# Attention scores from two float32r parts, with even and odd heads in the two halves of the array

## The edit

The split is into two parts in float32r, not three in bfloat16, so that four products of parts fill 32 rows. One row of zeros times minus one follows for the scores of the maximum, or two rows of the maximum's parts from row 33 on for the scores of the exponential. Even heads have rows 0 to 34, odd heads rows 64 to 98 of the stacks, which hold 8 slots of 512 float32 in each partition where they held 16 of 512 bfloat16. On TensorE the scores of two heads for the exponential are issued one after the other, then those for the maximum. Layer 0's mask is added by two matmuls of 64 columns on 64 rows for each head, where it was one of 128 columns on 128 rows. In layer 0 the other work of a quad moves to the middle of the next one. GpSimd does two operations for a split, where it did four. The stacks of one group take 8 DMAs of 64 KB (6 of 96 KB before), the maxima 4 (3 before).

```diff
+def stacked_rows(stack, j, g, end):
+
+    low = HALF * (j % 2)
+    return stack[low:low + end, 2 * g + j // 2, :].bitcast(F32R)
+
+
+def stack_parts(sp, stacks, scratch, g, stacked):
+
+    for which, stack in enumerate(stacks):
+        for half in range(2):
+            heads = (g * HG + 2 * half) * S
+            for i in range(PARTS):
+                low = HALF * half + i * SLAB
+                first, step = (i, 0) if which == 0 else (0, P * S)
+                src = bass.AP(scratch.tensor, (which * PARTS + first) * P * S + heads, [[step, PARTS], [H * S, D], [1, 2 * S]])
+                sp.dma_start(stack[low:low + SLAB, 2 * g:2 * g + 2, :].rearrange("p h t -> p (h t)"), src).then_inc(stacked, 16)
+
+
+def stack_max(sp, stack, rowmaxT, g, max_rows):
+
+    for half in range(2):
+        for i in range(PARTS):
+            row = HALF * half + MAXROW + i
+            src = (2 * i + half) * 2 * TT
+            sp.dma_start(stack[row:row + 1, 2 * g:2 * g + 2, :].rearrange("p h (t q) -> p (h t) q", q=P),
+                         rowmaxT[src:src + 2 * TT, :]).then_inc(max_rows, 16)
...
@@ def split(b, n, which) of layer 0; layer 1 alike
-                nc.gpsimd.tensor_scalar(parts[:, 0, :], f[:, :], 1.0, 0.0, ALU.mult, ALU.add).then_inc(split_step, 1)
-                pool.wait_ge(split_step, value(base + 1))
-                nc.gpsimd.tensor_tensor(f[:, :], f[:, :], parts[:, 0, :], ALU.subtract).then_inc(split_step, 1)
-                pool.wait_ge(split_step, value(base + 2))
-                held(pool, b)
-                nc.gpsimd.tensor_scalar(parts[:, 1, :], f[:, :], 1.0, 0.0, ALU.mult, ALU.add).then_inc(split_step, 1)
-                pool.wait_ge(split_step, value(base + 3))
-                nc.gpsimd.tensor_tensor(parts[:, 2, :], f[:, :], parts[:, 1, :], ALU.subtract).then_inc(split_step, 1)
+                nc.gpsimd.tensor_copy(parts[:, 0, :].bitcast(F32R), f[:, :]).then_inc(split_step, 1)
+                pool.wait_ge(split_step, value(4 * b + 2 * which + 1))
+                nc.gpsimd.tensor_tensor(parts[:, 1, :], f[:, :], parts[:, 0, :], ALU.subtract).then_inc(split_step, 1)
...
@@ scores_for_max, layer 0
-                nc.tensor.matmul(bank[:, 0:keys(t)], q_stack[n % 2][0:MAXROW, h, t * P:(t + 1) * P],
-                                 k_stack[n % 2][0:MAXROW, h, 0:keys(t)], start=True, stop=True).then_inc(s_mm, 1)
+                q, k = (stacked_rows(stacks[n % 2], j, g, ZEROROW + 1) for stacks in (q_stack, k_stack))
+                nc.tensor.matmul(bank[:, 0:keys(t)], q[:, t * P:(t + 1) * P], k[:, 0:keys(t)], start=True, stop=True).then_inc(s_mm, 1)
...
+            def scores_for_exp(b, n, g, t, pair):
+
+                banks = []
+                for j in pair:
+                    bank, taken = bank_of((g * TT + t) * HG + j)
+                    banks.append(st_bank[bank])
+                    if t == 0 and j == 0:
+                        pe.wait_ge(max_rows, value(16 * MAX_DMAS * (b * G + g + 1)))
+                    if n > 0 or taken > 0:
+                        pe.wait_ge(exp_done, value(UNITS * b + taken))
+                    q, k = (stacked_rows(stacks[n % 2], j, g, MAXROW + PARTS) for stacks in (q_stack, k_stack))
+                    nc.tensor.matmul(banks[-1][:, first(t):S], k[:, t * P:(t + 1) * P], q[:, first(t):S], start=True, stop=False)
+                for queries in range(2):
+                    for j, bank in zip(pair, banks):
+                        rows = slice(HALF * (j % 2), HALF * (j % 2 + 1))
+                        c0 = first(t) + HALF * queries
+                        last = nc.tensor.matmul(bank[:, c0:c0 + HALF], m["mask_rows_k"][rows, 1 + queries - j % 2, :], ident_bf[rows, rows],
+                                                start=False, stop=queries == 1)
+                        if queries == 1:
+                            last.then_inc(st_mm, 1)
...
@@ layer_one, tensor
-                nc.tensor.matmul(bank[:, :], k_stack[b % 2][:, h_, t * P:(t + 1) * P],
-                                 q_stack[b % 2][:, h_, :], start=True, stop=True).then_inc(t_mm, 1)
+                q, k = (stacked_rows(stacks[b % 2], j, g, MAXROW + PARTS) for stacks in (q_stack, k_stack))
+                nc.tensor.matmul(bank[:, :], k[:, t * P:(t + 1) * P], q, start=True, stop=True).then_inc(t_mm, 1)
...
-                    if e is not None:
-                        scores_for_exp(e, j)
-                    if a is not None:
-                        scores_for_max(a, j)
+                    for j in pair:
+                        if e is not None:
+                            scores_for_exp(e, j)
+                    for j in pair:
+                        if a is not None:
+                            scores_for_max(a, j)
...
-        dram["scratch"] = nc.dram_tensor("scratch", [2, PARTS, P, S], BF16, kind="Internal").ap()
+        dram["scratch"] = nc.dram_tensor("scratch", [2, PARTS, P, S], F32, kind="Internal").ap()
...
-        m["q_stack"] = [mem.sb(f"q_stack{i}", [P, H, S], BF16) for i in range(2)]
-        m["k_stack"] = [mem.sb(f"k_stack{i}", [P, H, S], BF16) for i in range(2)]
+        m["q_stack"] = [mem.sb(f"q_stack{i}", [P, H // 2, S]) for i in range(2)]
+        m["k_stack"] = [mem.sb(f"k_stack{i}", [P, H // 2, S]) for i in range(2)]
```

More of the change, by code:

```diff
@@ L24 @@
 BF16 = mybir.dt.bfloat16
+F32R = mybir.dt.float32r
 U32 = mybir.dt.uint32
@@ L38 @@
 VW = 32
-PARTS = 3
-STACK = PARTS * PARTS * D
-MAXROW = 96
+PARTS = 2
+HALF = P // 2
+SLAB = PARTS * D
+ZEROROW = PARTS * SLAB
+MAXROW = ZEROROW + 1
+STACK_DMAS = 8
+MAX_DMAS = 2 * PARTS
 SCALE = float(D) ** -0.5
-MINUS_ONES = -(1.0 + 0xBF80 * 2.0 ** -23)
 MASKED = -1e30
@@ L141, in load_constants, with fill @@
         set_ = ctx.enter_context(nc.semaphore("constants_set"))
-        q_cleared = ctx.enter_context(nc.semaphore("q_stacks_cleared"))
-        k_cleared = [ctx.enter_context(nc.semaphore(f"k_stack{i}_cleared")) for i in range(2)]
+        filled = ctx.enter_context(nc.semaphore("stacks_filled"))
         block = ctx.enter_context(nc.Block())
-        def zero(eng, stack, cleared):
-            eng.memset(stack[P // 2:P, :, :].rearrange("p h t -> p (h t)").bitcast(U32), 0).then_inc(cleared, 1)
+        def fill(eng, stack, constant):
+            eng.memset(stack[:, :, :].rearrange("p h t -> p (h t)"), constant).then_inc(filled, 1)
         @block.gpsimd
@@ L177, in _ @@
             pool.wait_ge(set_, 15)
-            zero(nc.gpsimd, m["k_stack"][1], k_cleared[1])
-            for i in range(2):
-                zero(nc.gpsimd, m["q_stack"][i], q_cleared)
+            fill(nc.gpsimd, m["k_stack"][1], -1.0)
+            fill(nc.gpsimd, m["q_stack"][1], 0.0)
         @block.vector
         def _(dve):
[L186 to L190, removed]
+            fill(nc.vector, m["k_stack"][0], -1.0)
+            fill(nc.vector, m["q_stack"][0], 0.0)
+            nc.vector.memset(m["rowmax_parts"][:, :], 0.0).then_inc(filled, 1)
         @block.sync
@@ L357, in stack @@
                     sp.wait_ge(st_mm, value(UNITS * (b - 2) + TT * HG * (g + 1)))
[L358 to L367, removed]
+                stack_parts(sp, (q_stack[n % 2], k_stack[n % 2]), scratch, g, stacked[g])
             def max_out(b, n, g):
                 sp.wait_ge(rowmaxT_ready, value(b * G + g + 1))
[L372 to L375, removed]
+                stack_max(sp, q_stack[n % 2], rowmaxT, g, max_rows)
             def body(i, n):
@@ L466, in split_max @@
                     pool.wait_ge(rowmaxT_mm, value(b * G + g))
[L467 to L476, removed]
+                nc.gpsimd.tensor_copy(high.bitcast(F32R), src).then_inc(rowmax_step, 1)
+                pool.wait_ge(rowmax_step, value(done + 1))
+                nc.gpsimd.tensor_tensor(low, src, high, ALU.subtract).then_inc(rowmax_step, 1)
             def body(i, n):
@@ L567, in use_misc @@
                 if kind == "max":
-                    pe.wait_ge(rowmax_step, value(4 * (b * G + k + 1)))
+                    pe.wait_ge(rowmax_step, value(2 * (b * G + k + 1)))
                     held(pe, b)
-                    nc.tensor.transpose(misc_bf[0:PARTS * HG * TT, 0:P],
-                                        rowmax_parts[:, :, :].rearrange("p a n -> p (a n)"), ident_bf[:, :]
-                                        ).then_inc(rowmaxT_mm, 1)
+                    nc.tensor.transpose(misc[:, 0:P], rowmax_parts[:, :], ident[:, :]).then_inc(rowmaxT_mm, 1)
                 if kind == "out":
@@ L593, in body @@
                     g, t = divmod(quad, TT)
-                    for j in range(HG):
-                        if j == HG // 2:
+                    for pair in ((0, 1), (2, 3)):
+                        if pair[0]:
                             if quad and r["e"]:
@@ L599, in body @@
                                 probs_v(i - 1, n - 1, QUADS - 1)
+                            if quad and (use := misc_use(quad - 1, i, r)):
+                                if before := previous_use(quad - 1, i, n):
```

(73 more changed lines are left out.)

69 lines of the change are left out of this document (29 added, 40 removed).

## What the kernel has to compute

```python
# layer 0: x = x + attn(layernorm(x)); causal
w = jnp.einsum('bhnd,bhmd->bhnm', q, k) * jax.lax.rsqrt(float(D))
w = jnp.where(mask > 0, w, NEG)
w = jax.nn.softmax(w, axis=-1)
attn = jnp.einsum('bhnm,bhmd->bhnd', w, v)
...
# x = x + top-2 of 8 experts (128 -> 512 -> 128, gelu)
# layer 1: x = x + attn(layernorm(x)); no mask
scores = jnp.einsum('bhtd,bhsd->bhts', q, k) / jnp.sqrt(jnp.asarray(HD, x.dtype))
probs = jax.nn.softmax(scores, axis=-1)
attn = jnp.einsum('bhts,bhsd->bhtd', probs, v)
...
# x = x + fp4 feed-forward (128 -> 352, silu gate, -> 128), weights and activations in blocks of 16
```

## Baseline

| | |
|---|---|
| median of 3 runs | 2449.83 us (2446.97 to 2451.63) |
| the profiled execution | 2453.75 us, span 2452.0 us |
| PE busy | 2087.7 us (85%), 13794 matmuls |
| DVE busy | 1659.1 us (68%) |
| ACT busy | 1379.5 us (56%) |
| POOL busy | 1020.8 us (42%) |

### Its profile

The page is one execution under the profiler, slowest core; times in us unless marked ns, Lnnn a source line. Parts: engine busy times, 40 slices in busy tenths (PEclk is TensorE's granted clock), DMA queues, the critical chain, the costliest instruction groups (busy, mean ns, idle before and its releaser), DMA issues. The chain is left out here.

```text
span 2452.0 us, 45148 instructions
## 1 busy us (share of the span) xinstructions
PE 2087.7 (85%) x13794; PEld 1111.7 (45%) x13794; DVE 1659.1 (68%) x4906; ACT 1379.5 (56%) x3057; POOL 1020.8 (42%) x1681
## 2 busy tenths in 40 slices
PE   2999999999996455699974999999999999999984
PEld 1345555555553444699961333333333333333333
DVE  3877788888882745111213888888888888888854
ACT  0466666666665001344430777677777777777772
POOL 5332333333311777100016556556555565664222
PEclk9799999999998555899985999999999999999996
DMA  5222221222210111444432221122211212211100
GB/s 167 69 82 68 67 87 60 84 76 75 84 54 19 39 46 56 122 143 141 144 98 69 73 73 52 53 66 66 61 55 59 63 55 61 65 58 45 57 6 13
DMA packets 154206, 173.61 MB, mean 71 GB/s; under 512 B 38440, under 2 KB 122096, under 8 KB 153840
## 3 DMA queue, kind: packets, MB, share of 16 engines
q1 hardware_dynamic: 144320, 153.33, 20.8%
q0 software_dynamic: 8192, 16.79, 2.3%
q10 hardware_dynamic: 1456, 0.60, 0.1%
HBM read 119.78 MB, written 49.28 MB: 69 GB/s over the span
## 5 line engine op out<-in xcount | busy, mean ns | idle before, releaser
L2094 DVE TENSOR_REDUCE l_rowmax<-bank 128x1 f32<-128x512 f32 x1024 | 643.1, 682 | 109.9 <-PE bank L1862 108.5
L2003 ACT ACTIVATE l_probs<-bank 128x512 f32<-128x512 f32 x1024 | 549.3, 606 | 136.3 <-PE bank L1872 136.0
L702 DVE CUSTOM_DVE_ANT_0 bank<-bank,mask_rows_q 128x512 f32<-128x512 f32 (+3 forms) x1024 | 478.3, 518 | 141.9 <-PE bank L518 135.9
L621 ACT ACTIVATE l_probs<-bank 128x512 f32<-128x512 f32 (+3 forms) x1024 | 402.8, 440 | 228.7 <-PE bank L534 219.3
L1862 PE MATMUL bank<-k_stack,q_stack 96*128 96x512 bf16 x1024 | 396.2, 389 | 67.2 <-DVE l_rowmax L2094 42.8
L1872 PE MATMUL bank<-q_stack,k_stack 128*128 128x512 bf16 x1024 | 387.8, 382 | 1.6 <-ACT l_probs L2003 1.4
L518 PE MATMUL bank<-k_stack,q_stack 96*128 96x512 bf16 (+3 forms) x1024 | 310.6, 312 | 38.6 <-DMA k_stack<-scratch 29.2
L531 PE MATMUL bank<-q_stack,k_stack 128*128 128x512 bf16 (+3 forms) x1024 | 303.7, 305 | 7.1 <-ACT l_probs L621 7.0
L1884 PE MATMUL bank<-l_probs,v_aug 128*32 128x512 f32 x2048 | 273.5, 606 | 29.5 <-ACT l_probs L2003 28.8
L534 PE MATMUL bank<-mask_rows_k,ident_bf 128*128 128x128 bf16 x1024 | 218.0, 219 | 0.0
L1872 PEld LDWEIGHTS bank<-q_stack,k_stack 128*128 128x128 bf16 x1024 | 99.4, 98 | 247.5 <-ACT l_probs L2003 167.2
(11 more groups left out here) (271 smaller groups left out, 3243.0 us busy)
## 6 DMA issues: line engine op xcount, KB each, us to landing
q_stack<-scratch SPq DMA_DIRECT2D x384, 96.0 KB
k_stack<-scratch SPq DMA_DIRECT2D x384, 96.0 KB
experts_w<-in_w SPq DMA_DIRECT2D x72, 256.0 KB, 2.5
scratch<-l_q_parts SPq DMA_DIRECT2D x32, 384.0 KB, 2.7
scratch<-l_k_parts SPq DMA_DIRECT2D x32, 384.0 KB, 3.3
experts_rows<-rows_in SPq DMA_DIRECT2D x72, 128.0 KB, 2.1
rows_out<-experts_y SPq DMA_DIRECT2D x72, 128.0 KB, 2.1
q_stack<-l_rowmaxT SPq DMA_DIRECT2D x384, 4.0 KB, 2.3
```

The lines of the kernel that those rows point to most:

```text
L621: nc.scalar.activation(probs[:, u % PSLOTS, c0:S], st_bank[bank_of(u)[0]][:, c0:S], ACT.Exp, scale=SCALE).then_inc(exp_done, 1)
L702: nc.vector.tensor_tensor_reduce(scores, scores, m["mask_rows_q"][:, S - keys(t):S], 1.0, LOWEST, ALU.add, ALU.max, rowmax[:, g % 2, c:c + ...
L2003: nc.scalar.activation(probs[:, (a * HG + j) % PSLOTS, :], bank[:, :], ACT.Exp, scale=SCALE).then_inc(t_read, 1)
L2094: nc.vector.tensor_reduce(rowmax[:, g % 2, c:c + 1], bank[:, :], X_AXIS, ALU.max).then_inc(s_read, 1)
```

## Timing with the edit

The kernel now needs 22.9% more time.

| | before | after |
|---|---|---|
| median of 10 runs | 2450.19 us (2441.92 to 2454.57) | 3011.92 us (2991.41 to 3027.4) |
| ratio to before | | 1.2289 (95%: 1.2254 to 1.2323) |
| profiled execution | 2453.75 us, span 2452.0 | 3009.51 us, span 3007.8 |
| first to last score matmul, layer 0 | 725 us | 1109 us |
| first to last score matmul, layer 1 | 1061 us | 1234 us |

Ratios in this document compare with executions of the kernel before from the same session, and leave out executions more than 1.5% above the fastest of their kernel.

The account below looks back on a forecast made before the run. TensorE was taken to set the pace in layer 1 (busy 977 of 1050 us) and to be busy 675 of 710 us in layer 0. The sum was 2450 - 110 (layer 1) - 30 (layer 0) = 2310 us, range 2210 to 2450.

Parts of the forecast that it names:

- prices at the full clock: Score matmuls, both layers: 512 columns start 0.22 us apart, a pair of heads taking 0.22 us instead of 0.44.
- a float32r pass costs one cycle a column and the halves overlap: Score matmuls: a float32r pass of 512 columns takes 0.22 us, and two heads run side by side in two array halves.
- the gain that the overlap brings: Attention stages: TensorE loses about 225 us of work in layer 1 and 140 in layer 0; 110 and 30 come back.
- The way to slower: Score matmuls: two cycles a column, halves not side by side; the scores' 730 us double, about 3000 us; slower 0.18.

## Afterwards

### Why the prediction was wrong

**Outcome.** The forecast was 2310 us, 2210 to 2450, with faster at 0.77; the kernel takes 3011.92 us.

**The step that failed: prices at the full clock.** The prediction took every duration from rows of the kernel before (0.22 us for a score matmul, so 0.22 us for a pair of heads in the two halves), where the granted clock was 0.97 to 0.99, and took for granted that it would stay there. No term for the clock was in the sum. The main cause of the measured outcome is that term: score matmuls on 33 or 35 of the array's 128 rows no longer keep the full clock. The granted clock fell to 0.63 in layer 0 and 0.78 in layer 1, and 1404 of their 2343 us ran at the half clock or had no clock record yet, 49 + 23 before. Changing the rows of the score matmuls alone, to all 64 of each half with zeros in q on the added ones, brings the time from 3011.92 to 2637.74 us and the clock to 0.86 and 0.96. Cutting the score matmuls of the old bfloat16 kernel to 33 or 35 rows in one half of the array, which leaves six of the nine products out, takes its layer 1 from 1061 to 1306 us and from 0.99 to 0.78, with no pair and no float32r in it. Rows are not the whole of it: with 64 rows in each half and bfloat16 the clock is still 0.92 and 0.94, and issuing the old kernel's score matmuls in the new order took its layer 1 from 0.99 to 0.97. The Trainium skill, "TensorE: Matmul & The Clock Gate", Part 1, says that a gate passes 4 or all 8 of 8 clock pulses by how busy the array has been. The trace agrees on the two levels, 0.5 and 1. But PE was busy 1063 of 1105 us in the slow layer 0, so the busy share of the records alone doesn't tell which level is granted; how many rows the matmuls use counted here as well.

**Right in kind: a float32r pass costs one cycle a column and the halves overlap.** The prediction inferred both from float32 matmuls and transposes and from the four column strips of the probabilities times values. At the full clock a pair of 512 columns can be followed by the next pair 0.24 us later. The Trainium skill, "TensorEngine Tiling (Array Packing)", Key Properties, says that different tiles run in parallel; the trace agrees, with both matmuls of a pair starting together in one line of 0.40 us, where one alone took 0.38 in the kernel before.

**Wrong in size: the gain that the overlap brings.** The prediction had 140 us. Without the loss of clock it would have been about nothing, by an estimate: at the full clock eight score matmuls take 3.98 us in layer 1 (4.12 before), 36 us over the stage, and 3.02 in layer 0 (2.74 before), 70 us the other way. The prediction's price of 0.22 us for a pair was too low for float32r. The step from the first pair after other work to the next is 0.34 us at the full clock and 0.59 at the half, against 0.24 and 0.41 when the same kernel reads the upper halves of the values as bfloat16. The weight loads take 0.18 us in float32r and 0.10 in bfloat16. With that bfloat16 reading the kernel takes 2792.39 us (one execution) instead of 3011.92, and at 64 rows 2583.67 instead of 2637.74. Four score matmuls between other work usually take 0.67 us when they go as two whole pairs; before they took 0.88 to 0.97, so the saving is 0.2 to 0.3 us and not 0.44. And the two matmuls of a pair start together in only 666 of 1024 cases in layer 1 and 509 of 1024 in layer 0; otherwise one comes later. In layer 1 the weight loads of the score matmuls waited 149 us for VectorE's maximum and 140 us for ScalarE's exponential, near the 147 and 167 before. The new order alone, in the old kernel, costs 0.8%.

**The way to slower.** The strongest way to a slower kernel that the prediction named ended at about 3000 us, close to the measured time, by two cycles a column and halves that take turns. Neither happened: at the full clock a pass takes one cycle a column, and whole pairs start together. That the number was met, by another mechanism, is luck.

**Open.** With all 64 rows and bfloat16 the kernel is still 5.4% behind, nearly all in layer 0, which takes 842 us against 725. The two half masks for each head, the place of the other work in the next quad and the float32 stacks are left of the change, and they weren't tried alone. No run shows what the overlap itself is worth: issuing the 64-row kernel head by head, meant to take most of it away, left 582 of layer 1's 1024 pairs starting together (616 before) and took 2652.21 us.

### What to carry to other kernels

Before cutting a contraction to fewer rows, or packing heads into halves of the array, ask what holds TensorE's clock: here score matmuls on 33 or 35 rows instead of 96 or 128 went with a fall of the clock from 0.97 to 0.63 in a stage that was 96% busy, and padding to the full 64 rows of each half, with zeros in one operand, gave most of it back for no extra columns. Durations read at one granted clock price a change only if the change keeps that clock, so put the clock in the sum as a term. And look at how many pairs really start together before counting on an overlap: here VectorE and ScalarE, 83% and 71% busy in layer 1 before, free the banks, and a third of the pairs there didn't.

### What the runs showed of the hardware that was not expected

- The granted clock depends on the rows that matmuls use and not only on how densely they are issued: in layer 1, bfloat16 matmuls in the same order went from 0.99 to 0.78 when they used 33 or 35 rows of one half in place of 96 or 128. Rows that add only zero products (zeros in q, minus ones in k) count: they brought the float32r kernel with pairs from 0.78 to 0.96.
- A stage can run at the half clock with no record of it. The old kernel on 33 or 35 rows shows 1.00 over the whole of layer 0, its first clock record comes 1781 us into the span, and 256 columns take 0.19 us in layer 0, where the full clock would need 0.11. The step from one start to the next is the safer reading.
- Going from a matmul on all 128 rows to one in a half of the array, or back, took about 0.10 us more than the columns at the half clock. The Trainium skill, "TensorEngine Tiling (Array Packing)", Key Properties, says that changing the tiling mode drains the engine. The trace fits this, with these 0.10 us.
- A float32r weight load of 128 columns took 0.18 us at the full clock and 0.28 to 0.34 at the half clock; a bfloat16 one 0.09 to 0.10 and 0.10 to 0.15. With float32r the step from a first pair to the next was 0.34 us at the full clock, in bfloat16 0.24.
- The two halves of the array keep their own order: matmuls issued as exponential and maximum of one head, then of the next, started as the two for the exponential together at 1903.86 us and the two for the maximum together at 1904.20 us.
